# Edge weight in the node one-hot for three of seven groups of a graph layer

**Profile.** The page is one execution under the profiler, slowest core; times in us unless marked ns, Lnnn a source line. Parts: engine busy times, 40 slices in busy tenths (PEclk is TensorE's granted clock), DMA queues, the critical chain, the costliest instruction groups (busy, mean ns, idle before and its releaser), DMA issues.

```text
span 5251.9 us, 202065 instructions
## 1 busy us (share of the span) xinstructions
PE 4287.6 (82%) x71174; PEld 3545.3 (68%) x71174; DVE 3657.5 (70%) x6083; ACT 3328.7 (63%) x13887; POOL 3786.3 (72%) x3737
## 2 busy tenths in 40 slices
PE   1277777777777777777777759999999999999999
PEld 1276677777777767777767747777777777777775
DVE  8788888888888888888888744444444444444443
ACT  5399999999999999999998823333333333333332
POOL 4277777777777777777777747777777777777774
PEclk8699999999999999998999859999999999999999
DMA  1344443444344433333223334444444444444443
GB/s 66 130 116 117 116 117 117 118 112 114 116 118 117 114 86 85 85 86 82 85 81 84 95 94 112 112 111 111 111 111 111 111 111 111 111 111 111 111 111 78
DMA packets 530595, 550.73 MB, mean 105 GB/s; under 512 B 121200, under 2 KB 492048, under 8 KB 529527
## 3 DMA queue, kind: packets, MB, share of 16 engines
q1 hardware_dynamic: 413733, 455.52, 30.0%
q0 software_dynamic: 116800, 94.44, 9.1%
HBM read 457.36 MB, written 92.22 MB: 105 GB/s over the span
## 4 chain that ended last, share of the span: by engine, by line
PE 40%; ACT 9%; POOL 7%; issue 4%; DMA 3%; SPq 1%; DVE 0%; ACTq 0%; POOLq 0%; DVEq 0%
PE ps L1620 9%; PE ps L1631 7%; PE ps L1613 5%; POOL slot_attributes L675 5%; ACT xres L814 4%; PE ps L1617 4%; ACT ea L824 3%; PE ps L1504 3%; PE ps L1513 2%; PE ps L1599 2%; PE ps L1506 2%; PE ps L1499 2%; DMA slot_attributes<-g,stage_slot 1%; POOL g L636 1%; ACT cells_more L814 1%
## 5 line engine op out<-in xcount | busy, mean ns | idle before, releaser
L636 POOL DMA_INDIRECT g<-table,stage x2100 | 2118.8, 1009 | 763.0 <-issue 545.6
L675 POOL DMA_INDIRECT slot_attributes<-g,stage_slot x1550 | 1577.7, 1018 | 485.7 <-issue 454.4
L814 ACT ACTIVATE xres<-xres,quad 128x98 f32<-128x98 bf16 x4160 | 1179.9, 448 | 0.1
L1555 PE MATMUL ps<-rows 128*64 128x64 f32 x20384 | 844.2, 236 | 232.2 <-DVE rows L1213 231.9
L888 ACT ACTIVATE relw<-ps 128x448 f32<-128x448 f32 x434 | 237.1, 546 | 1220.5 <-PE ps L1620 1124.5
L824 ACT ACTIVATE ea<-ps,rows 128x64 f32<-128x64 f32 x4368 | 986.9, 369 | 31.0 <-PE ps L1555 29.1
L1555 PEld LDWEIGHTS ps<-rows 128*64 128x64 f32 x20384 | 754.2, 147 | 286.9 <-DVE rows L1213 272.2
L1566 PE MATMUL ps<-rel_b,ea 128*64 128x112 f32 x8736 | 668.5, 280 | 243.0 <-ACT ea L824 240.0
L1566 PEld LDWEIGHTS ps<-rel_b,ea 128*64 128x64 f32 x8736 | 534.2, 147 | 302.7 <-ACT ea L824 292.4
L926 DVE TENSOR_TENSOR rel_b<-ps,rows 128x784 f32<-128x784 f32 x728 | 700.7, 963 | 3.8 <-PE ps L1566 3.7
L1620 PEld LDWEIGHTS ps<-rows 128*64 128x64 f32 x12152 | 425.7, 137 | 243.0 <-issue 222.4
(11 more groups left out here) (197 smaller groups left out, 6431.0 us busy)
## 6 DMA issues: line engine op xcount, KB each, us to landing
rows<-cell_rows SPq DMA_DIRECT2D x1162, 224.0 KB
slot_attributes<-g SPq DMA_DIRECT2D x62, 784.0 KB
relw<-slot_attributes SPq DMA_DIRECT2D x434, 112.0 KB
g<-table,stage POOLq DMA_INDIRECT x2100
ea<-in_edge_attr_dram SPq DMA_DIRECT2D x315, 80.0 KB
g<-in_edge_attr_dram SPq DMA_DIRECT2D x310, 80.0 KB
slot_attributes<-g,stage_slot POOLq DMA_INDIRECT x1550
table<-rows SPq DMA_DIRECT2D x20, 312.5 KB
```

The source lines that it names most:

```text
L636: nc.gpsimd.indirect_dma_start(out=g[:, s, j, :], out_offset=None, in_=table_dram[L][:, :], in_offset=bass.IndirectOffsetOnAxis(ap=stage[: ...
L675: nc.gpsimd.indirect_dma_start(out=ea_dram[:, :], out_offset=bass.IndirectOffsetOnAxis(ap=stage_slot[:, c:c + 1], axis=0), in_=ea_out[:, u ...
L814: last = nc.scalar.mul(cells_kw[s % RING][:, j, v, :], cell_oh[:, k, :], kv_row[:, v, k:k + 1])
L1555: last = nc.tensor.matmul(found_p(g)[h * POS:(h + 1) * POS, n, :], lo_oh[:, HOT_AT[g], n, h, :], tab[:, h * HALF + g * GT + n, :], start=T ...
```

**Timings so far.**

- median of 3 runs: 5285.28 us (5259.26 to 5294.18)
- profiled execution: 5253.67 us, its span 5251.9 us
- PE busy: 4287.6 us (82%)
- DVE busy: 3657.5 us (70%)
- ACT busy: 3328.7 us (63%)
- POOL busy: 3786.3 us (72%), 3737 instructions
- stretch 900 to 1200 us (layer 0): PE 232.82, DVE 262.00, ACT 276.69, POOL 231.60 us busy; granted clock 0.92
- stretch 2100 to 2400 us (layer 0): PE 230.11, DVE 253.32, ACT 275.16, POOL 232.03 us busy; granted clock 0.92
- ACT writes of `stage_slot`, one for a loop body, in 900 to 1200 us: 11, the first at 908.6, the last at 1176.2 us
- ACT, 128x448 elements out of PSUM in one instruction (L888, between the layers' other work): 546 ns mean

**Computes.**

```python
def layer0(features, src, dst, edge_w, weight, b):
    degs = segment_sum(ones_like(edge_w), dst, num_segments=12500)
    norm = where(degs > 0, rsqrt(degs), 0.0)[:, None]
    h = features * norm
    msg = h[src] * edge_w[:, None]              # the edge weight
    agg = segment_sum(msg, dst, num_segments=12500)
    return (agg * norm) @ weight.T + b

h = maximum(layernorm(x), 0.0)
x = x + layer0(h, src, dst, edge_weight, w0, b0)
h = maximum(layernorm(x), 0.0)
x = x + layer1(h, edge_index, edge_attr_32, We, be, W1, b1, W2, b2)
```

**Modification.** A constant names groups 2, 4 and 6. For these ACT copies the group's seven found rows out of PSUM as one block, without the weight, and DVE writes the node one-hot with the edge weight in place of the one: seven instructions of 128x112 (compare, then multiply) in place of one of 128x784. DVE waits for the weights of the round ahead of them, and ACT's write of the next round's weights waits for the last one-hot of the round before. The other four groups are as they were.

```diff
+    WEIGHED_HOT = (2, 4, 6)
...
             def slot_weights(r):
                 act.wait_ge(b_slot, r + 1)
                 wait(act, b_msg, NGRP * r)
+                wait(act, b_oh, NGRP * r)
                 nc.scalar.copy(slot_w, slot_kv[:, 1, :]).then_inc(b_weight, 1)
...
             def weigh_rows(r, g):
                 act.wait_ge(b_found, NGRP * r + g + 1)
                 wait(act, b_agg, done_before(r, g, FOUND_AT))
                 if g == 0:
                     act.wait_ge(b_weight, r + 1)
+                if g in WEIGHED_HOT:
+                    nc.scalar.copy(found[FOUND_AT[g]], found_p(g)).then_inc(b_msg, 1)
+                    return
                 for n in range(GT):
                     m = g * GT + n
                     last = nc.scalar.mul(found[FOUND_AT[g]][:, n, :], found_p(g)[:, n, :], slot_w[:, m:m + 1])
                 last.then_inc(b_msg, 1)
...
                 def mark_nodes(r, g):
                     dve.wait_ge(b_d, r + 1)
                     wait(dve, b_agg, done_before(r, g, PAIR_AT))
+                    if g in WEIGHED_HOT:
+                        dve.wait_ge(b_weight, r + 1)
+                        for n in range(GT):
+                            m = g * GT + n
+                            last = nc.vector.tensor_scalar(slot_oh[:, g % 2, n, :], iota_d, slot_d[:, m:m + 1], slot_w[:, m:m + 1],
+                                                           ALU.is_equal, ALU.mult)
+                        last.then_inc(b_oh, 1)
+                        return
                     mul(slot_oh[:, g % 2, :, :], iota_d.unsqueeze(1).to_broadcast([P, GT, DW]),
                         slot_d[:, g * GT:(g + 1) * GT].unsqueeze(2).to_broadcast([P, GT, DW]), ALU.is_equal).then_inc(b_oh, 1)
```

**After the run.** New time over old: 1.0155, so slower.

The changed kernel took 5360.82 us (median of 4 runs, 5344.92 to 5362.48) against 5274.35 us (median of 4) for the kernel before: ratio 1.0155, 95% interval 1.0111 to 1.0199. It is slower. The kernel before ran faster beside the experiments, 5257.07 and 5253.27 us (medians of 14 and 7 runs); against 5257.07 us the changed kernel's ratio would be 1.0197, and with that figure the ratios of the experiments compare.

The account below looks back on a forecast made before the run. The prediction took POOL's indirect transfers to bound layer 0: nothing in the 102 bodies POOL fills, a few us, perhaps 5 to 10, in bodies at either end without scatters. It forecast 5278 us, range 5240 to 5310.

Parts of the forecast that it names:

- POOL paces the loop, ACT has slack: Layer 0 loop: POOL's 20 transfers with 0.3 us gaps fill the 26.76 us body; ACT waits 1.6 us a body for scatters.
- ACT's saving: ACT in a loop body: 21 scaled copies (4.7 us) go, three block copies of at most 0.55 us come, about 3.1 us less.
- 21 small instructions cost 4.0 us against 2.7, 1.3 us more a body: DVE in a loop body: 21 instructions of 128x112 replace three one-hots of 0.89 us each, adding 1.3 us.
- The 0.19 us: DVE: time after which the nearest 128x112 instruction was followed, taken as the price of each small one-hot.
- DVE reaches 24.7 us, under POOL's 26.7: Layer 0 loop body: DVE's busy time rises from 23.4 to 24.7 us and stays below POOL's 26.7 us.
- The way to the other side that the prediction named: DVE: 0.27 us small one-hots need 26.4 us, passing POOL by half a us a body, about 5335 us; slower-by-over-1% chance 0.09.
- Nothing in the bodies that POOL fills: Layer 0: no change in the 102 bodies POOL fills; perhaps 5 to 10 us in end bodies without scatters.

**Why the prediction was wrong.**

The prediction was 5278 us, no change, because POOL (GpSimd), whose indirect transfers fill the loop body, paces layer 0, and DVE would stay under it. The kernel took 5360.82 us. **The main cause is that the 21 small one-hot instructions of a loop body made DVE the engine that sets the body in the first 62 loop bodies of layer 0, at 28.3 us in place of POOL's 26.7 us.** In the later bodies, where DVE no longer computes scatter addresses, the change costs 0.2 us a body. With the small one-hots and ACT's scaled copies as before the kernel was 1.98% slower; with both new waits removed and the small instructions kept it was still 1.83% slower, and its body was 28.30 us; with one group in place of three it was 0.20% faster, and its body was 26.70 us.

- "POOL paces the loop, ACT has slack": right. POOL's 20 transfers with their 0.3 us gaps filled 26.7 us, and taking work from ACT won nothing, neither in the whole change nor with the block copies alone (0.64% slower). ACT's saving, forecast at 3.1 us a body, was (1521.54/1234 - 1285.83/1165) x 20 = 2.6 us.
- "21 small instructions cost 4.0 us against 2.7, 1.3 us more a body": this step failed. They take 0.30 us each, 2.11 us for seven, 6.3 us a body, so 3.7 us more: the price of one small one-hot is the term that was mis-sized, and it is enough to decide, since 23.4 + 3.7 = 27.1 us of work alone exceed 26.7. The 0.19 us was read from a single addition of 128x112 with no scalar read per partition, and it was the distance to the next, different instruction. Start to start, a comparison with one scalar took 0.243 us, with two scalars and two operations 0.30 us. The Trainium skill, "VectorE: DVE Perf Modes", section "The TRN2 errata — SBUF-src ops pay a fixed extra latency per instruction", gives 120 + FD cycles at 0.96 GHz from PSUM to SBUF. For 112 elements that is an estimate of 242 ns, which agrees with the 0.243 us of one scalar; for two scalars the trace's 0.30 us decides.
- "DVE reaches 24.7 us, under POOL's 26.7": this compared busy time with a pace. Besides its 23.4 us of work DVE had idle time in a body that more slack does not remove: in the changed kernel, where it is the bound, 28.33 - 27.12 = 1.2 us are left, over half of it one wait of 0.75 us for PE ahead of a one-hot in each body (8.3 us in 11). Work and fixed idle time gave 24.6 us before; with 3.7 us more, 28.3 us, the body that was measured. The 1.2 us come from the changed kernel itself, so that agreement alone proves little; with one group in place of three the same sum gives 24.6 + 1.24 = 25.8 us, under POOL's 26.7, and the body did stay at 26.70 us. With the forecast's 1.3 us DVE would have needed 25.9 us and stayed under POOL.
- The way to the other side that the prediction named, small one-hots of 0.27 us each with which DVE passes POOL by half a us a body, was the right mechanism. It gave 5335 us; the runs showed 0.30 us each and 1.6 us more a body, but in 62 bodies only.
- "Nothing in the bodies that POOL fills": missed a second cost. POOL's transfers are not of fixed length: with the block copies and the old one-hots they took 0.5 us more in a body, and the kernel lost 0.64% without ACT's new wait and 0.75% with it. In the changed kernel this lies hidden under DVE's longer body.

What stays open: whether the 0.06 us of the second scalar belong to its read or to the multiplication, since the run dropped both; and the exact order of events by which the lighter ACT moves DVE's pair onto a scatter. That the scatter and the pair meet otherwise is measured; the steps between were not isolated. Open too is what lengthens the gathers, which with one-scalar small one-hots made up the whole growth of the transfers.

**What to carry to other kernels.**

Before work is moved onto an engine that is "only" 87% busy, add the idle time that it can't give up to its work, and compare that sum with the loop body: here 23.4 + 1.2 us left 2.1 us of room, and the move cost 3.7. Those 1.2 us were known only from the changed kernel, where DVE is the bound; before the change, 23.4 + 3.7 us would have been enough to see that it passes POOL. Price a split one-hot by a row of the same operation with the same scalar operands, from start to next start, not by another operation of the same size. And where the pacing engine is not the one that is relieved, the relief is worth nothing, so even a small cost beside it decides: one group moved cost nothing (its body stayed at 26.70 us), three did.

**What the runs showed of the hardware.**

- An indirect transfer issued by POOL took 0.97 us, but 1.35, 1.75 or 1.78 us where it met a pair of DVE instructions with both inputs in SBUF, and ended within 0.03 us of the second of them, in every one of the 48 bodies from 600 to 1900 us both in the kernel before and with the block copies and the old one-hots. Over 600 to 1900 us all that transfers took above 0.97 us each came to 1.3 us a body in the kernel before and 1.8 us with the block copies and the old one-hots; the meeting with that pair is 0.47 and 0.81 us of it. So work whose own length does not change can slow the pacing engine by where in time it falls.
- DVE comparisons of 128x112 out of PSUM, back to back, from start to start: 0.243 us each with one scalar per partition, 0.30 us with two scalars and a multiplication, while one instruction of 128x784 took 0.89 us.
- TensorE's granted clock in layer 0 (250 to 1900 us), a mean of stretches at its two levels of 1.2 and 2.4 GHz, fell from 0.93 to 0.87 in the changed kernel. It did not set the body: with the small one-hots alone the clock was 0.88 and with the block copies alone 0.89, at bodies of 28.30 and 27.21 us.
